# A two-stage attention and gated-MLP kernel: when weights are cast, in which order the softmax steps run, and when results are stored

## The diff under test

The casts of the first layer's w1 are issued one in every second group of the first attention, the others one at each of the first 19 tiles of the second stage (`cast_w1`, `cast_w2`). N comes right after T in the list, ahead of the side items. For the first five tiles S stands one head ahead, in two pairs of PSUM banks by turns. The last tile's output projection, norm and transpose get places of their own in the list, in between the MLP items. Rows of x and of the scale have two buffers and are loaded two units ahead, each store is issued one unit later, and the loads of w2 wait until the MLP's ninth w1 item.

```diff
@@ -575,13 +575,6 @@
         for wn in ("wq", "wk", "wv"):
             e.dma_start(self.wf[wn][:, :, :], dr[wn + "_f0"].rearrange("(k p) c -> p k c", p=128)
                         ).then_inc(sem("d_" + wn), 16)
-        for l in range(2):
-            for j in range(11):
-                e.dma_start(dr[f"s_w1{l}"][j * 512:(j + 1) * 512, :], dr[f"w1_f{l}"][j * 512:(j + 1) * 512, :]
-                            ).then_inc(sem(f"d_pc{l}"), 16)
-            for q in range(4):
-                e.dma_start(dr[f"s_w2{l}"][q * 128:(q + 1) * 128, :], dr[f"w2_f{l}"][q * 128:(q + 1) * 128, :]
-                            ).then_inc(sem(f"d_pc{l}"), 16)
 
         seq = self.items()
         nd = 0
@@ -594,6 +587,8 @@
                     self.normed(e, g - 1)
                 if c and p % 2 and t == 4:
                     self.residual(e, 4 * (c - 1) + p // 2)
+                if t == 6 and g % 2 == 0 and g < 22:
+                    self.cast_w1(e, 0, g // 2)
                 continue
             if c == 3:
                 if p == 0:
@@ -609,6 +604,16 @@
                 self.gain(e, nd - 1)
             nd += 1
         self.gain(e, nd - 1)
+
+    def cast_w1(self, e, l, j):
+
+        e.dma_start(self.dr[f"s_w1{l}"][j * 512:(j + 1) * 512, :], self.dr[f"w1_f{l}"][j * 512:(j + 1) * 512, :]
+                    ).then_inc(self.sem(f"d_pc{l}"), 16)
+
+    def cast_w2(self, e, l, q):
+
+        e.dma_start(self.dr[f"s_w2{l}"][q * 128:(q + 1) * 128, :], self.dr[f"w2_f{l}"][q * 128:(q + 1) * 128, :]
+                    ).then_inc(self.sem(f"d_pw{l}"), 16)
 
     def normed(self, e, g):
         sem = self.sem
@@ -686,7 +691,7 @@
         self.t2 = m.f32(512)
         self.qkb = m.bf16(2 * 512).rearrange("p (b c) -> p b c", b=2)
         self.tab = m.f32(2 * 256).rearrange("p (b w d) -> p b w d", b=2, w=4)
-        self.scv = m.f32(2 * 256).rearrange("p (l w d) -> p l w d", l=2, w=4)
+        self.scv = m.f32(256).rearrange("p (w d) -> p w d", w=4)
         self.nrm = m.f32(4 * 8).rearrange("p (w c) -> p w c", w=4)
         self.pr = m.bf16(2 * 640).rearrange("p (b c) -> p b c", b=2)
         self.pT = m.bf16(2 * 640).rearrange("p (b c) -> p b c", b=2)
@@ -702,7 +707,7 @@
         self.b1 = m.f32(4 * HID_T).rearrange("p (l w k) -> p l w k", l=2, w=2)
         self.zr = m.f32(2 * 512).rearrange("p (b c) -> p b c", b=2)
         self.zo = m.f32(2 * 512).rearrange("p (b c) -> p b c", b=2)
-        self.xs = m.f32(2 * 512).rearrange("p (b c) -> p b c", b=2)
+        self.xs = m.f32(2 * 2 * 512).rearrange("p (b w c) -> p b w c", b=2, w=2)
         self.th = m.f32(512)
         assert m.at <= self.top - 3 * 2048
 
@@ -710,37 +715,54 @@
 
         seq = [("Z", 0), ("Q", 0, 0), ("R", 0, 0), ("Q", 0, 1), ("R", 0, 1), ("Y", 0), ("X", 0)]
         mlp, room = [], 0.0
-        for s in range(NS + 2):
+        seq.append(("S", 0, 0))
+        for s in range(NS):
             for i in range(8):
                 last = (s, i - 1) if i else (s - 1, 7)
-                room = self.mlp_items(seq, mlp, room) if s >= NS else room
-                if s < NS:
+                ahead = (s, i + 1) if i < 7 else (s + 1, 0)
+                if s >= 5 and (s, i) != (5, 0):
                     seq.append(("S", s, i))
+                elif s < 5 and i < 7:
+                    seq.append(("S",) + ahead)
                 room = self.mlp_items(seq, mlp, room)
-                if s < NS:
-                    seq.append(("E", s, i))
-                if 0 <= last[0] < NS:
+                seq.append(("E", s, i))
+                if last[0] >= 0:
                     seq.append(("T",) + last)
+                seq.append(("N", s, i))
                 if s + 1 < NS and i in (0, 1, 2, 5, 7):
                     seq.append({0: ("Z", s + 1), 1: ("Q", s + 1, 0), 2: ("Q", s + 1, 1),
                                 5: ("Y", s + 1), 7: ("X", s + 1)}[i])
-                if 1 <= s <= NS and i in (3, 4):
+                if s >= 1 and i in (3, 4):
                     seq.append(("O", s - 1, i - 3))
                 if s >= 2 and i == 6:
                     seq.append(("U", s - 2))
                     if s % 4 == 1:
                         mlp.extend(self.mlp_chunk((s - 2) // 4))
+                if s < 5 and i == 7:
+                    seq.append(("S",) + ahead)
                 room = self.mlp_items(seq, mlp, room)
-                if 0 <= last[0] < NS:
+                if last[0] >= 0:
                     seq.append(("V",) + last)
                 if s + 1 < NS and i in (1, 2):
                     seq.append(("R", s + 1, i - 1))
-                if 1 <= s <= NS and i in (6, 7):
+                if s >= 1 and i in (6, 7):
                     seq.append(("L" if i == 6 else "H", s - 1))
-                if s < NS:
-                    seq.append(("N", s, i))
+
+        for it in (("T", NS - 1, 7), ("U", NS - 2), ("V", NS - 1, 7), ("O", NS - 1, 0), ("O", NS - 1, 1),
+                   ("L", NS - 1), ("H", NS - 1)):
+            seq.append(it)
+            room = self.mlp_items(seq, mlp, room)
+        while mlp and mlp[0][0] != "W":
+            seq.append(mlp.pop(0))
+        seq.extend(mlp[0:8])
+        seq.append(("U", NS - 1))
+        mlp = mlp[8:] + self.mlp_chunk(7)
         seq.extend(mlp)
         return seq
+
+    def score_bank(self, u):
+
+        return self.bank(0 if u < 40 and u % 2 else 4, 2)
 
     def mlp_items(self, seq, mlp, room):
         room = min(room + 1.0, 2.0)
@@ -847,11 +869,12 @@
                 w = (min(s % NT, 4) + 1) * 128
                 if h == 0:
                     self.after_side(e, ("X", s))
-                if u:
-                    e.wait_ge(sem("a_exp"), u)
+                back = 1 if u >= 40 else 2
+                if u >= back:
+                    e.wait_ge(sem("a_exp"), u + 1 - back)
                 for c0 in range(0, w, 512):
                     c1 = min(w, c0 + 512)
-                    i = e.matmul(self.bank(4, 2)[:, c0:c1], self.qTr[kp:kp + 64, s % 2, h // 2, :],
+                    i = e.matmul(self.score_bank(u)[:, c0:c1], self.qTr[kp:kp + 64, s % 2, h // 2, :],
                                  self.kTr[kp:kp + 64, h // 2, c0:c1], start=True, stop=True, tile_position=(kp, 0))
                 i.then_inc(sem("p_s"), 1)
             elif kind == "T":
@@ -887,7 +910,9 @@
                         e.wait_ge(sem("a_gel"), HID_T * m + kt - 1)
                     else:
                         e.wait_ge(sem("v_h4"), HID_T * m + kt - 1)
-                elif m:
+                elif m == 0:
+                    e.wait_ge(sem("a_exp"), 40)
+                else:
                     e.wait_ge(sem("v_w2"), 8 * m - (3 if kind == "G" else 1) + kt)
                 b = kt % 2 + (0 if kind == "G" else 2)
                 for k in range(KT):
@@ -969,7 +994,7 @@
                 e.wait_ge(sem("p_s"), u + 1)
                 if u >= 2:
                     e.wait_ge(sem("a_exp"), u - 1)
-                S2 = self.bank(4, 2)[:, 0:w]
+                S2 = self.score_bank(u)[:, 0:w]
                 e.tensor_tensor(S2, S2, self.mask[:, m0:m0 + w], ALU.add).then_inc(sem("v_add"), 1)
                 e.wait_ge(sem("v_add"), u + 1)
                 e.tensor_reduce(self.col[:, u % 2, 0:1], S2, axis=AX.X, op=ALU.min).then_inc(sem("v_msk"), 1)
@@ -1125,7 +1150,7 @@
                 if u >= 2:
                     e.wait_ge(sem("p_t"), u - 1)
                 c = self.col[:, u % 2, :]
-                e.activation(self.pr[:, u % 2, 0:w], self.bank(4, 2)[:, 0:w], AF.Exp, bias=c[:, 0:1], scale=-1.0,
+                e.activation(self.pr[:, u % 2, 0:w], self.score_bank(u)[:, 0:w], AF.Exp, bias=c[:, 0:1], scale=-1.0,
                              accum_out=c[:, 1:2]).then_inc(sem("a_exp"), 1)
             elif kind == "V":
                 s, h = it[1], it[2]
@@ -1173,13 +1198,13 @@
 
         def tables(s):
             e.wait_ge(sem(f"d_tab{s % 2}"), 16 * (s // 2 + 1))
-            e.tensor_tensor(self.tab[:, s % 2, :, :], self.tab[:, s % 2, :, :], self.scv[:, s // NT, :, :],
+            e.wait_ge(sem("d_scv"), 16 * (s // NT + 1))
+            e.tensor_tensor(self.tab[:, s % 2, :, :], self.tab[:, s % 2, :, :], self.scv[:, :, :],
                             ALU.mult).then_inc(sem("g_tab"), 1)
 
         zload(0)
         zload(1)
         e.dma_start(self.wo[:, :, :], dr["wo_f0"].rearrange("(k p) c -> p k c", p=128)).then_inc(sem("d_wo"), 16)
-        e.wait_ge(sem("d_scv"), 32)
         tables(0)
         for it in self.seq:
             kind = it[0]
@@ -1221,6 +1246,12 @@
                 if s:
                     self.side_done(e, ("U", s - 1))
                 e.tensor_tensor(self.h2b[:, :], self.hn[:, :], self.lb[:, :], ALU.add).then_inc(sem("g_h"), 1)
+                if s < 4:
+                    self.cast_w2(e, 0, s)
+                elif s < 15:
+                    self.cast_w1(e, 1, s - 4)
+                elif s < 19:
+                    self.cast_w2(e, 1, s - 15)
                 if s == NT - 1:
```

(68 more changed lines are left out.)

## What the kernel has to compute

```python
xn = layernorm(x)
# first attention, 16 heads of 64, all 2048 keys
w = relu(einsum('bhqd,bhkd->bhqk', q, k) / sqrt(64))
w = w / (sum(w, -1) + 1e-6)
s = layernorm(xn + einsum('bhqk,bhkd->bhqd', w, v) @ w_out + b_out) * gamma + beta
# second network, DEPTH = 2
def layer(z):
    q, k, v = split(shift_token(z) @ wqkv)               # 8 heads of 64
    q, k = rotary(l2norm(q) * qs, l2norm(k) * ksc)
    z = z + local_attention(q, k, v) @ wo                # softmax over the last 512 keys
    h = layernorm(shift_token(z)) * lg + lb
    a, g = split(h @ w1 + b1)
    return z + (a * gelu(g)) @ w2 + b2
out = x + s * silu(layer1(layer0(xn)))
```

## The kernel as it stood

| | before |
|---|---|
| time, median of 3 runs | 2845.64 us (2843.07 to 2866.18) |
| time of the profiled execution | 2838.68 us |
| its span, on the slowest core | 2837.0 us |
| TensorE matmuls busy | 2268.9 us (80%) |
| VectorE (DVE) busy | 1520.6 us (54%) |
| ScalarE (ACT) busy | 1212.1 us (43%) |
| GpSimd (POOL) busy | 690.4 us (24%) |
| data moved by DMA | 336.55 MB |

### Profiler output for the unedited kernel

One profiled execution on the slowest core, in us unless ns is written; L12 is line 12 of the kernel. 1 busy time (PEld: TensorE's weight loads), 2 busy tenths in 40 slices (PEclk: granted clock), 3 DMA queues, 4 the chain that ended last, 5 costly groups with the idle time before them and its releaser, 6 DMA issues.

```text
span 2837.0 us, 45912 instructions; the slowest of 8 cores (2809.6 to 2837.0 us)
## 1 busy us (share of the span) xinstructions
PE 2268.9 (80%) x12928; PEld 980.1 (35%) x12928; DVE 1520.6 (54%) x2536; ACT 1212.1 (43%) x2072; POOL 690.4 (24%) x577
## 2 busy tenths in 40 slices
PE   5999995599725556998998798898898798798495
PEld 2443332133301223444443343344443343343142
DVE  3436663367514566665765564565675666573121
ACT  2227774377512223543643552552553464352110
POOL 0003121132521222213222222222224213312304
PEclk9999998799955666999999999999999899899697
DMA  9209999931160112345345646345335444434544
GB/s 204 94 30 158 110 122 119 121 86 31 60 175 23 32 40 59 101 125 170 109 124 166 140 116 201 115 116 179 115 104 168 142 118 146 145 113 130 174 137 125
DMA packets 134176, 336.55 MB, mean 119 GB/s; under 512 B 14480, under 2 KB 31120, under 8 KB 128624
## 3 DMA queue, kind: packets, MB, share of 16 engines
q1 hardware_dynamic: 113056, 273.83, 30.8%
q0 software_dynamic: 20880, 59.77, 17.2%
HBM read 334.61 MB, written 84.93 MB: 148 GB/s over the span
## 4 chain that ended last, share of the span: by engine, by line
PE 42%; DMA 18%; DVE 13%; issue 11%; ACT 5%; another core or an unknown queue 4%; POOL 4%; SPq 1%; DVEq 1%; POOLq 0%; ACTq 0%
DMA arena<-arena 11%; PE psum L894 8%; PE psum L818 6%; PE psum L910 5%; PE psum L329 4%; PE psum L290 4%; PE psum L307 3%; PE psum L335 3%; DMA arena<-scr_s 2%; PE psum L834 2%; PE psum L864 2%; PE psum L283 2%; DVE arena L986 2%; DMA arena<-scr_w 1%
## 5 line engine op out<-in xcount | busy, mean ns | idle before, releaser
L894 PE MATMUL psum<-arena 128*128 128x512 bf16 (+1 forms) x2816 | 684.2, 390 | 20.8 <-ACT arena L1117 20.8
L894 PEld LDWEIGHTS psum<-arena 128*128 128x128 bf16 (+1 forms) x2816 | 266.0, 100 | 362.1 <-issue 98.1
L910 PE MATMUL psum<-arena 128*128 128x512 bf16 (+1 forms) x1408 | 347.0, 395 | 41.9 <-DMA arena<-scr_w 41.7
L1128 ACT ACTIVATE arena<-psum,arena 128x640 bf16<-128x640 f32 (+4 forms) x256 | 186.3, 728 | 436.6 <-DVE arena L975 421.8
L519 ACT ACTIVATE arena<-psum 128x1024 bf16<-128x1024 f32 x288 | 288.1, 1023 | 183.2 <-PE psum L307 183.2
L419 DVE TENSOR_SCALAR arena<-psum 128x1024 bf16<-128x1024 f32 x224 | 273.1, 1223 | 104.9 <-PE psum L307 104.6
L864 PE MATMUL psum<-arena 128*128 128x128 bf16 x1120 | 111.5, 229 | 246.8 <-DVE arena L986 213.3
L1219 POOL TENSOR_TENSOR arena<-arena 128x1024 f32<-128x1024 f32 x32 | 78.8, 2464 | 701.0 <-DVE arena L1021 701.0
L818 PE MATMUL psum<-arena 128*128 128x512 bf16 x768 | 219.6, 436 | 18.7 <-DVE arena L943 5.1
L329 PE MATMUL psum<-arena 128*64 128x512 bf16 x1024 | 207.0, 398 | 20.9 <-ACT arena L539 13.9
L910 PEld LDWEIGHTS psum<-arena 128*128 128x128 bf16 (+1 forms) x1408 | 136.1, 101 | 239.2 <-issue 109.4
(11 more groups left out here) (115 smaller groups left out, 2957.1 us busy)
## 6 DMA issues: line engine op xcount, KB each, us to landing
arena<-scr_w SPq DMA_DIRECT2D x352, 256.0 KB, 3.0
arena<-scr_w SPq DMA_DIRECT2D x32, 1408.0 KB, 9.0
scr_w<-w_f POOLq DMA_DIRECT2D x22, 1024.0 KB, 179.1
arena<-scr_xn SPq DMA_DIRECT2D x32, 512.0 KB, 4.6
scr_z<-arena SPq DMA_DIRECT2D x32, 512.0 KB, 10.1
arena<-scr_z SPq DMA_DIRECT2D x64, 256.0 KB, 4.7
scr_w<-w_f POOLq DMA_DIRECT2D x8, 1408.0 KB, 261.4
arena<-x SPq DMA_DIRECT2D x16, 512.0 KB, 6.2
```

The costliest lines, as they stand in the source:

```text
L894: i = e.matmul(self.bank(b)[0:rows, :], self.w1[:, n % 6, k, 0:rows], self.h2T[:, m % 2, k, :], start=(k == 0), stop=(k == KT - 1))
L910: i = e.matmul(self.bank(n % 4), self.h4[0:rows, kt, t * 128:(t + 1) * 128], self.w2[0:rows, gi % 3, j, :], start=(kt == 0), stop=(kt == H ...
```

## Measured

New time over old: 0.9533, so faster.

The changed kernel takes 2736.72 us (median of 4 executions, 2707.18 to 2800.38); the median includes executions in which half of the chip ran slower, while every ratio, as the 0.9533 here (interval 0.9449 to 0.9616), and every time given with "about" leaves these out. Measured once more beside the experiments, the ratio to the kernel before was 0.957 (0.9555 to 0.9585), some 122 us less. The profiled execution took 2732.14 us, with a span of 2730.5 us.

What follows compares the result with a forecast made beforehand. Bounds: the cast burst filling DMA, the serial chain in the first five tiles, later waits for normalised rows and weights, and the end. Gains of 180 us less 10 given back made 2670 us, range 2590 to 2745.

Steps and rivals of the forecast that it cites:

- The casts in the first stage: First attention, 440 to 560 us: casts in one go fill the DMA engines, 56 us lost; spreading them gains 50 us.
- the scores a head ahead take the softmax out of the chain: First five tiles: with early normalisation, shift copy and DVE work remain, about 40 us a tile instead of 50; 45 us gained.
- N's own worth: Later tiles: transposes wait 111 us for normalised rows; normalising ahead of the side work gains 45 us.
- The moved casts: Second stage: casts of 22 MB now share the DMA engines with its loads; 10 us given back.
- stores that no longer hold up the loads: Second-stage MLP: the 27 us wait for second-layer weights falls; 20 us gained.
- The end: 74 us after the last first-layer product: a second buffer for x and scale hides most loads; 20 us gained.
- The rival: Second stage: DVE waits for exponentials, holding MLP evictions, 1 us for each of 216 heads; 2930 us; chance of slower 0.03.

Runs made afterwards that it cites:

- the repeat: The changed kernel itself, nothing altered, measured once more beside the experiments on one chip: ratio 0.957 to the kernel before, about 2711 us.

## Looking back

### Why the prediction was right in the whole and wrong in its parts

The forecast was 2670 us, in a range of 2590 to 2745: 180 us of gains and 10 given back (from 2845.64 us these make 2676). Measured were 2736.72 us, near the slow edge; by the second measurement the change is worth 4.3%, 122 us. That the range held is in part luck, as the first stage gained at least 24 us more than its term and so covered a part of what the others lacked. Measured gains are medians over the cores, the end from tile 31 on:

| gain, us | first stage | first five tiles | 26 tiles after | end |
|---|---|---|---|---|
| forecast | 50 | 45 | 45 + 20 - 10 | 20 |
| measured | 74 to 77 | 28 to 29 | 11 to 16 | 5 to 6 |

**The main cause.** Two parts of the change make the gain, and each was measured alone in the kernel before: spreading the casts (ratio 0.9819, 51 us less) and normalising sooner in DVE's order (0.9773, 64 us less). The first keeps the small loads and stores of the first stage from standing behind the casts; the second alone brings TensorE's waits for normalised rows from 213 us down to 18. Their product, 0.9596, is within the noise what the whole change gave, 0.957 (0.9555 to 0.9585). The other parts (scores a head ahead, the last tile, two buffers, later stores) come to about nothing beside these two. They were not run by themselves, and what they are worth depends on the two. With the casts spread but N late they make the ratio 0.9888 where the casts alone had 0.9819, so there they cost about 20 us; with N sooner but the casts in one go they make it 0.9717 where N sooner alone had 0.9773, so there they gained about 16 (the intervals stand just apart both times).

**The casts in the first stage: the mechanism was right, the term too small.** The forecast took 50 us, from the stretch between 440 and 560 us alone. The second stage's first tile begins 74 us sooner in the changed kernel, and 71 us sooner with the casts alone. The stall reached beyond that stretch: between 400 and 600 us TensorE did 906 matmuls before and 1368 after, and 462 at the later rate are 68 us. Before, a load of 512 KB took 66.8 us to land, and GpSimd's items for the residual (L626) and the norm (L633) stood behind such loads and stores; after, it took 4.9 us, and GpSimd had neither wait. GpSimd's waits from 420 to 570 us before:

```profile
POOL arena L633 <- DMA scr_s<-arena: 56.2, 2, 28.2
POOL arena L626 <- DMA arena<-scr_xn: 51.8, 3, 23.8
```

DVE adds these residual rows to a result in PSUM, and TensorE's scores waited 55.4 us for that DVE item between 400 and 600 us before, and not at all after. The lower clock of that stretch (0.76 against 1.00) is a small part: a matmul took 0.154 us against 0.138, by which we estimate 7 us for 416 of them. The DMA engines moved as many packets for the loads and stores as for the casts (584 each from 440 to 560 us), but the casts' were 5.7 times as large on average. The Trainium skill, page "DMA: Bandwidth & Descriptors", section "Queues, rings and completion order", says that a DMA engine takes turns between its queues by whole packets; the equal counts are in line with taking turns, as they are in two more runs with the burst (606 and 608, 603 and 603). A packet of the profile is here one transfer, of 4 KB for the loads and stores and of 22 or 32 KB for the casts; that this is what the page calls a packet, no run shows.

**The first five tiles: the step that failed is that the scores a head ahead take the softmax out of the chain.** The forecast had 45 us for them and N together, 28 were measured. N sooner alone gave 21 us (230.6 to 209.4). The scores ahead without it gave nothing (232.1 us with N put back at its late place), and beside it, with all other parts, 7. The forecast went from 50 us a tile to 40. But only the later of these tiles took 50 us before, the five together 230.6 or 46 each; and the chain of waits after still holds pieces of the softmax, as the mask addition on DVE, and one row-shift copy in every tile, 43 us apart and not 40:

```profile
865.06 13.36 DMA arena<-arena
...
908.39 13.35 DMA arena<-arena
...
951.78 13.33 DMA arena<-arena
```

**The tiles after these: N's own worth was right.** The forecast took 45 us; alone, N gave 12 us in tiles 5 to 15 and 30 in tiles 16 to 30. In the changed kernel only 11 to 16 of these 42 us are seen, because two other parts, the moved casts and the late stores, take them back together: undoing either one of the two returns 18 to 25 us, so their losses are not to be added up.

**The moved casts: a right sign, and too small.** The forecast gave back 10 us for casts that share the DMA engines with the loads; alone they cost 17 us in tiles 5 to 30, 12 of them in one tile, 17 to 18, where both layers' loads meet the casts of w2. Put back into the first stage in the changed kernel, they return 20 to 25 us. The forecast expected the loads to suffer; it is a store that does. In the changed kernel the chain of waits of that tile reads (L1070 is the eviction of the second MLP product):

```profile
1646.01 25.14 DMA scr_z<-arena
1671.24 0.70 DVE arena L1070
```

A store of 256 KB takes 25 us to land, the eviction on DVE waits for its buffer, and what T, V and S need of DVE stands behind it in DVE's order.

**The stores: the step "stores that no longer hold up the loads" failed, with its 20 us.** (A unit is one 128x512 piece of the second product.) A store issued a unit later frees its buffer a unit later, and DVE waited 95 us for such buffers (69 in the repeat), where before it did not. With each store in its own unit the kernel took 0.9518 of the time before (0.9489 to 0.9547) against 0.957. And SyncE is still held up: the load of x two units ahead waits for GpSimd's result of the same unit. SyncE's waits for it, before (840 to 2837 us, L1373 is the store) and after (760 to 2730 us, L1335 is the load of x):

```profile
SPq L1373 <- POOL arena L1243: 175.2, 31, 12.4
```

```profile
SPq L1335 <- POOL arena L1274: 124.6, 30, 9.2
```

So TensorE's wait for w2 went from 41.7 us to 35.7 only, and waits of 53.2 us for w1 came up, which with N sooner alone were there too (33.4 us between 842 and 2500 us).

**The end: 20 us forecast, 7 found** (74 us after the last product with w1 before, 66.5 after). The loads of x and scale are off the chain, but a unit now goes round DVE (L1070), ScalarE (L1184), DVE (L1073) and GpSimd (L1272) in order. In the second profile of the changed kernel, lines of the chain:

```profile
2642.96 4.81 PE psum L935 x21
2648.00 0.70 DVE arena L1070
2648.84 0.64 ACT arena L1184
2649.58 0.70 DVE arena L1073
2650.48 1.27 POOL arena L1272
2651.95 1.16 issue
2653.11 1.27 POOL arena L1265
2654.54 0.70 DVE arena L1070
...
2664.96 1.27 POOL arena L1274
...
2667.18 8.11 DMA arena<-scr_w
```

From one L1070 to the next are 6.5 us, more than the 4.8 us of matmuls that a unit needs; the forecast counted 38 us of matmuls and most of the loads, and nothing for this round. And the last load of w2 still starts only after a result of GpSimd (L1274).

**The rival did not come true.** It was that DVE, waiting in order for each exponential, would hold up the MLP by 1 us a head. The wait is there, 156.5 us in 206 waits, 0.76 us each. But this cost the kernel less than it gained: with N sooner alone DVE waits 175 us for exponentials, and the kernel is 64 us faster. DVE was busy for 54% of the span before, so most of this wait can stand in place of idle time that it had anyway; that it does was not measured by itself.

### What to carry to other kernels

A wait is worth its length only where nothing else holds the engine: bringing 213 us of waits for one item down to 18 gave 64 us, which the part alone shows and the total doesn't. Where a burst of large background copies shares the DMA engines with small loads that an engine waits for, spread the copies out, and look at the time to landing of the small ones; in the stage that they move to, look for the buffer that is freed last. A store moved behind later work also moves the moment at which its buffer is free, and here it gained nothing, since the issuing queue still stopped at the same result for something else.

### What the runs showed of the hardware

How long a small transfer takes depends on what else is queued: with the casts queued and a DMA share of 1.00, a 512 KB load landed after 66.8 us, and with a DMA share of 0.28 after 4.9.

The row-shift copy, 127 rows and 254 KB, takes 13.4 us in the first five tiles both before and after, 19 GB/s, while a 512 KB load of 128 rows lands in 4.9. The Trainium skill, page "DMA: Bandwidth & Descriptors", section "Why a DMA increments its semaphore by 16 and not by 1", says that a copy over 127 partitions from a hardware queue, as SyncE's is here, goes to one engine instead of 16. The trace agrees: while the copy runs alone (964 to 966.9 us before) the DMA share is 0.07, about one sixteenth, at 25 GB/s. No run here tried another shape.
